# Second attention of a fused transformer block: rotary projection, sine differences and value products rearranged

## The edit

The projection by the turned weights goes (`wb` shrinks from 896 to 512 columns). The sine term is instead taken from the same projection, and multiplied by a turned random matrix `r_turned`, so that all three groups use two matmuls per tile, and `rope` with its GpSimd additions goes. All four differences are VectorE's. The bias of the values is added by a matmul into PSUM, the factor -2/NE moves into the constants of the ordering matmul, and VectorE's products read the values from PSUM; GpSimd's read the copy in SBUF. In the second tile VectorE takes six of the eight key heads, GpSimd two, and the pair sum of GpSimd goes there. The residual of the other tile is made in one VectorE addition, after the first spread.

```diff
+            dve.scalar_tensor_tensor(out=r_turned[:], in0=vec[:, V_R_TURNED:V_R_TURNED + NE].unsqueeze(1).broadcast_to([P, HG, NE]), scalar=float(1.0 / (2.0 * np.pi)),
+                                     in1=cst2[:, C2_TURNED_E:C2_ALL].rearrange("p (h e) -> p h e", e=NE), op0=ALU.mult, op1=ALU.mult).then_inc(s["r_block"], 1)
...
-        K_DVE, K_POOL = [(0, 2), (4, 6)], [(2, 4), (6, HKV)]
+        K_DVE, K_POOL = [[(0, 2), (4, 6)], [(0, 2), (4, 6), (6, HKV)]], [[(2, 4), (6, HKV)], [(2, 4)]]
...
         # GpSimd
-                pool.tensor_tensor(rope[:, f, :], q_cos[:, f, :], q_sin[:, f, :], ALU.add).then_inc(s["rope_pool"], 1)
-            differences(pool, 1, *K_HALVES[1]).then_inc(s["diff_pool"], 1)
-            pool.tensor_tensor(v_b[:], v_b[:], v_bias[:].unsqueeze(1).broadcast_to([P, 2, P]), ALU.add).then_inc(s["v_b"], 1)
...
-            pool_products(2)
-            pool_products(3)
-            pair_sum(1)
+            pool_products(1, 0)
...
         # VectorE
             def rotated_sin(f):
-                dve.scalar_tensor_tensor(out=q_sin[:, f, :], in0=QK[f][:, OWN:2 * OWN], scalar=vec[:, V_BROT + f:V_BROT + f + 1],
+                dve.scalar_tensor_tensor(out=q_sin[:, f, :], in0=QK[f][:, 0:OWN], scalar=vec[:, V_BQ + f:V_BQ + f + 1],
...
+                products(dve, t, *K_DVE[t][i], V_OUT[:, t * P:(t + 1) * P]).then_inc(s["prod_dve"], 1)
...
             differ(0, 1)
+            hidden_rest(dve, "0o", 1)
             differ(1, 0)
-            hidden_rest(dve, "0o", 1)
+            differ(1, 1)
...
             mixed_products(1, 1)
-            dve.tensor_tensor(x2[:, 2, :], T[0][:, 0:D], xbias[:, 2, :], ALU.add).then_inc(s["x2_oth"], 1)
+            mixed_products(1, 2)
...
+                if t == 0:
+                    dve.tensor_tensor(xres[:, 0, :], T[0][:, 0:D], xbias[:, 2, :], ALU.add).then_inc(s["x2_oth"], 1)
...
         # TensorE
-                return tok(V_OUT[:, t * P:(t + 1) * P], xT_hi, xT_lo, tile(t), wb_hi, wb_lo, 6 * P, 7 * P)
+                pe.matmul(V_OUT[:, t * P:(t + 1) * P], cst[:, C_BLOCK:C_BLOCK + P], v_bias[:], start=True, stop=False)
+                return tok(V_OUT[:, t * P:(t + 1) * P], xT_hi, xT_lo, tile(t), wb_hi, wb_lo, 3 * P, 4 * P, first=False)
...
+                for i, (term, r) in enumerate(((q_cos, r_block), (q_sin, r_turned))):
+                    pe.wait_ge(s["rope_parts"], 2 * f + 1 + i)
+                    for t in range(2):
+                        ins = pe.matmul(FEATURES[t][:, f * 64:(f + 1) * 64], term[:, f, t * P:(t + 1) * P], r[:].rearrange("p h e -> p (h e)"),
...
-                    feat(QK[f][:, 0:OWN], wb_hi, wb_lo, f * P, slice(0, OWN))
-                    feat(QK[f][:, OWN:2 * OWN], wb_hi, wb_lo, (3 + f) * P, slice(0, OWN)).then_inc(s["qk_b"], 1)
+                    feat(QK[f][:, 0:OWN], wb_hi, wb_lo, f * P, slice(0, OWN)).then_inc(s["qk_b"], 1)
```

More of the change, by code:

```diff
@@ L58 @@
 C2_COS, C2_SIN, C2_BLOCK_E = 0, OWN, 2 * OWN
-C2_ALL = C2_BLOCK_E + HG * NE
-V_BQK, V_BUP, V_BQ, V_BROT, V_SLOPE, V_SLOPE_COL, V_R = 0, 4, 12, 15, 18, 34, 36
-V_ALL = V_R + NE
+C2_TURNED_E = C2_BLOCK_E + HG * NE
+C2_ALL = C2_TURNED_E + HG * NE
+V_BQK, V_BUP, V_BQ, V_SLOPE, V_SLOPE_COL, V_R = 0, 4, 12, 15, 31, 33
+V_R_TURNED = V_R + NE
+V_ALL = V_R_TURNED + NE
 W_BV, W_BOUT, W_BDN, W_BO, W_BVB = 0, D, 2 * D, 3 * D, 4 * D
@@ L79 @@
 BIAS_COLS = HT // 2 * P
-WB = 2 * (D + P) + P
+WB = D + 2 * P
 def orders(half):
@@ L114, in shape_constants @@
     place = p[:, None] % HD == np.arange(HD)[None, :]
-    c[:, C_PLACE:C_PLACE + HD] = place
-    c[:, C_PLACE + 3 * HD:C_PLACE + 4 * HD] = place
+    c[:, C_PLACE:C_PLACE + HD] = -2.0 / NE * place
+    c[:, C_PLACE + 3 * HD:C_PLACE + 4 * HD] = -2.0 / NE * place
     for first, rows in ((0, (R_UP + 2 * RANK, R_DN + RANK)), (1, (R_UP + RANK, R_DN + 2 * RANK))):
@@ L132, in shape_constants @@
     c2[:, C2_COS:C2_COS + OWN] = np.cos(ang)
-    c2[:, C2_SIN:C2_SIN + OWN] = np.where((p % HD < NE)[:, None], -np.sin(ang), np.sin(ang))
-    c2[:, C2_BLOCK_E:] = p[:, None] // HD == np.arange(HG * NE)[None, :] // NE
+    c2[:, C2_SIN:C2_SIN + OWN] = np.sin(ang)
+    block_e = p[:, None] // HD == np.arange(HG * NE)[None, :] // NE
+    c2[:, C2_BLOCK_E:C2_TURNED_E] = block_e
+    c2[:, C2_TURNED_E:] = np.where((p % HD < NE)[:, None], 1.0, -1.0) * block_e
     return c, c2
@@ L167, in hybrid_block @@
         out_f, out_hi, out_lo = sb("out_f", [P, KT, D]), sb("out_hi", [P, KT, D], F32R), sb("out_lo", [P, KT, D], F32R)
-        wb_f, wb_hi, wb_lo = sb("wb_f", [P, KT, WB]), sb("wb_hi", [P, KT, WB], F32R), sb("wb_lo", [P, KT, WB], F32R)
-        qkv_f, qkv_hi, qkv_lo = (t[:, :, 0:3 * D] for t in (wb_f, wb_hi, wb_lo))
+        qkv_f, qkv_hi, qkv_lo = sb("qkv_f", [P, KT, 3 * D]), sb("qkv_hi", [P, KT, 3 * D], F32R), sb("qkv_lo", [P, KT, 3 * D], F32R)
+        wb_f, wb_hi, wb_lo = (t[:, :, 0:WB] for t in (qkv_f, qkv_hi, qkv_lo))
         wo_f, wo_hi, wo_lo = out_f, out_hi, out_lo
@@ L190, in hybrid_block @@
         q_decay, k_decay, blk_decay = sb("q_decay", [P, KT, P]), sb("k_decay", [P, H]), sb("blk_decay", [P, KT])
-        r_block = sb("r_block", [P, HG, NE])
+        r_block, r_turned = sb("r_block", [P, HG, NE]), sb("r_turned", [P, HG, NE])
         with nc.sbuf_tensor("xin", [P, SLOTS + 1, D], F32) as xin:
@@ L220, in hybrid_block @@
         x2, xres, v_b = carve(sb("after", [P, HT * NQ]), (3, D), (2, D), (2, P))
-        rope, = carve(qT[:].rearrange("p g n -> p (g n)"), (2, OWN))
         q_cos, q_sin, mix = carve(up_f[:].rearrange("p k n -> p (k n)"), (3, OWN), (3, OWN), (2, HKV * H))
@@ L238, in hybrid_block @@
                   "scores_ready probs_ready pv_done o_ready o_hi o_lo attn_out xb0 xb1 xb2 xb3 x1_ready x2_ready x2_oth "
-                  "qk_b v_b_proj v_b rope_parts rope_pool q_sq squares_ready p_ready v_bias v_moved norm_chain norm_sq norm_root phase_chain phase_ready diff_dve diff_pool sin_ready sq_sin "
+                  "qk_b v_b_proj rope_parts q_sq squares_ready p_ready v_bias v_moved norm_chain norm_sq norm_root phase_chain phase_ready diff_dve sin_ready sq_sin "
                   "mix_sums mix_ready prod_dve prod_pool prod_pair otr_ready spread_dve spread_act mixed_ready mixed_hi mixed_lo attn_b_out y_ready").split():
@@ L278, in hybrid_block @@
         SPREAD_ACT = 3
-        WARM_START, WARM_PHASES, WARM_LAST = 2, 2, 13
-        K_DVE, K_POOL = [(0, 2), (4, 6)], [(2, 4), (6, HKV)]
+        WARM_START, WARM_PHASES, WARM_LAST = 2, 3, 13
+        K_DVE, K_POOL = [[(0, 2), (4, 6)], [(0, 2), (4, 6), (6, HKV)]], [[(2, 4), (6, HKV)], [(2, 4)]]
         K_HALVES = [(0, HKV // 2), (HKV // 2, HKV)]
@@ L286, in mix_of, with products @@
             return mix[:, t, :].rearrange("p (k h) -> p k h", k=HKV)[:, k0:k1]
-        def products(e, t, k0, k1):
+        def products(e, t, k0, k1, values):
             n = k1 - k0
@@ L292, in products @@
                                    mix_of(t, k0, k1).unsqueeze(3).broadcast_to([P, n, H, HD]),
-                                   v_b[:, t, :].rearrange("p (k d) -> p k d", k=HKV)[:, k0:k1].unsqueeze(2).broadcast_to([P, n, H, HD]),
+                                   values.rearrange("p (k d) -> p k d", k=HKV)[:, k0:k1].unsqueeze(2).broadcast_to([P, n, H, HD]),
                                    ALU.mult)
@@ L368, in _ @@
             sp.wait_ge(s["qkv_lo"], 6)
-            sp.dma_start(wb_f[:], wb).then_inc(s["wb_in"], 16)
+            sp.dma_start(wb_f, wb).then_inc(s["wb_in"], 16)
             sp.dma_start(cst2[:], table2).then_inc(s["table2_in"], 16)
@@ L464, in _ @@
             bias_to(1, xbias[:, 2:3, :], xn[:, 3:4, :], W_BDN)
+            pool.wait_ge(s["xb1"], 2)
+            pool.tensor_tensor(xbias[:, 2, :], xbias[:, 2, :], row[:, W_BO:W_BO + D], ALU.add).then_inc(s["xb1"], 1)
             pool.wait_ge(s["wo_hi"], 1)
             pool.tensor_tensor(wo_lo[:], wo_f[:], low(wo_hi[:]), ALU.subtract).then_inc(s["wo_lo"], 1)
-            for f in range(2):
-                pool.wait_ge(s["rope_parts"], 2 * f + 2)
-                pool.tensor_tensor(rope[:, f, :], q_cos[:, f, :], q_sin[:, f, :], ALU.add).then_inc(s["rope_pool"], 1)
             pool.wait_ge(s["moved_in0"], 16)
@@ L474, in _, with pool_products @@
             pool.tensor_tensor(xres[:, 1, :], xres[:, 1, :], row[:, W_BO:W_BO + D], ALU.add).then_inc(s["xb2"], 1)
[L475 to L486, removed]
-            differences(pool, 1, *K_HALVES[1]).then_inc(s["diff_pool"], 1)
-            pool.wait_ge(s["v_bias"], 1)
-            pool.wait_ge(s["v_moved"], 1)
-            pool.tensor_tensor(v_b[:], v_b[:], v_bias[:].unsqueeze(1).broadcast_to([P, 2, P]), ALU.add).then_inc(s["v_b"], 1)
-            pool_products(0)
-            pool_products(1)
-            pair_sum(0)
-            pool_products(2)
-            pool_products(3)
-            pair_sum(1)
-            pool.wait_ge(s["x2_oth"], 1)
-            pool.tensor_tensor(xres[:, 0, :], x2[:, 2, :], row[:, W_BO:W_BO + D], ALU.add).then_inc(s["xb2"], 1)
```

(88 more changed lines are left out.)

## What the kernel has to compute

```python
q = (x @ Wq.T + bq)   # 16 heads of 16; k and v: 8 heads of 16
q = q * cos + _rotate_half(q) * sin        # k likewise
k, v = jnp.repeat(k, 2, axis=heads), jnp.repeat(v, 2, axis=heads)
def _softmax_kernel(x, R):                 # R: 8 x 16
    x = x / jnp.maximum(norm(x), 1e-06)
    p = jnp.einsum('...d,ed->...e', x, R)
    return concat([sin(p), cos(p)]) / sqrt(16)
kv  = jnp.einsum('bhsf,bhsd->bsfd', kp, v)     # sums over heads, per token
out = jnp.einsum('bhsf,bsfd->bhsd', qp, kv)
x = x + out.reshape(b, s, 256) @ Wo.T + bo
```

## The kernel as it stood

| | before |
|---|---|
| median of 3 runs | 118.17 us |
| profiled execution, its own time | 118.01 us |
| its span on the slowest core | 115.8 us |
| TensorE busy | 102.6 us (89%) |
| VectorE busy | 78.5 us (68%) |
| ScalarE busy | 55.5 us (48%) |
| GpSimd busy | 50.8 us (44%) |
| chain that ended last, by engine | PE 66%, DVE 24%, DMA 4% |

### Profiler output for the unedited kernel

How to read it: one execution, slowest core, us unless ns; L and a number is a source line. 1 busy time by engine, 2 the same in 40 slices (tenths; PEclk the granted TensorE clock), 3 DMA queues, 4 the chain that set the end, 5 groups by cost and what they waited for, 6 DMA issues and landing times.

```text
span 115.8 us, 2148 instructions; the slowest of 8 cores (114.5 to 115.8 us)
## 1 busy us (share of the span) xinstructions
PE 102.6 (89%) x834; PEld 85.8 (74%) x834; DVE 78.5 (68%) x182; ACT 55.5 (48%) x121; POOL 50.8 (44%) x46
## 2 busy tenths in 40 slices
PE   0934999999979999899999999996787999999990
PEld 0302986996425766499999999996776969799990
DVE  0299364769999888995476854589999656744211
ACT  5035699999942453555223143259903535223200
POOL 7008910980946996445990302406686700000000
PEclk9996569999999999999999999999999999999999
DMA  4999999970000100000000200000000000000011
GB/s 88 225 257 304 311 277 290 340 263 24 3 0 0 54 36 6 0 0 6 0 0 0 45 0 6 0 0 0 0 6 3 0 0 6 0 0 0 0 45 45
DMA packets 2761, 7.64 MB, mean 66 GB/s; under 512 B 448, under 2 KB 1088, under 8 KB 2496
## 3 DMA queue, kind: packets, MB, share of 16 engines
q1 hardware_dynamic: 2608, 7.45, 21.4%
q10 hardware_dynamic: 144, 0.07, 0.2%
HBM read 7.12 MB, written 0.26 MB: 64 GB/s over the span
## 4 chain that ended last, share of the span: by engine, by line
PE 66%; DVE 24%; DMA 4%; issue 3%; ACT 1%; DVEq 0%
PE bank L1052 9%; PE bank L1054 9%; PE bank L1053 9%; PE bank L1208 4%; DMA xin<-x 4%; DVE attending L275 3%; PE bank L1092 3%; PE bank L1163 3%; PE bank L1392 3%; DVE v_pad L302 3%; PE bank L1067 3%; DVE xn L710 2%; PE bank L1223 2%; PE bank L1087 2%; PE bank L1279 2%
## 5 line engine op out<-in xcount | busy, mean ns | idle before, releaser
L1052 PE MATMUL bank<-dn_hi,h_hi 128*128 128x256 f32 x40 | 11.5, 288 | 1.8 <-DVE h_lows L342 1.8
L1208 PE MATMUL bank<-q_heads,kT 128*128 128x512 f32 x24 | 12.1, 605 | 0.7 <-DVE attending L275 0.7
L342 DVE SCALAR_TENSOR_TENSOR h_lows<-bank,h_hi 128x512 fp32r<-128x512 f32 x10 | 6.8, 688 | 6.7 <-ACT h_hi L611 6.7
L1053 PE MATMUL bank<-dn_hi,h_lows 128*128 128x256 f32 x40 | 11.3, 282 | 0.0
L1054 PE MATMUL bank<-dn_lo,h_hi 128*128 128x256 f32 x40 | 11.3, 281 | 0.0
L611 ACT ACTIVATE h_hi<-bank 128x512 fp32r<-128x512 f32 x10 | 6.0, 599 | 10.9 <-PE bank L1054 9.1
L1052 PE MATMUL bank<-xT_hi,up_hi 128*128 128x256 f32 (+1 forms) x36 | 10.1, 281 | 0.0
L1053 PE MATMUL bank<-xT_hi,up_lo 128*128 128x256 f32 (+1 forms) x36 | 10.0, 279 | 0.0
L1054 PE MATMUL bank<-xT_lo,up_hi 128*128 128x256 f32 (+1 forms) x36 | 10.0, 279 | 0.0
L1052 PEld LDWEIGHTS bank<-dn_hi,h_hi 128*128 128x128 f32 x40 | 7.5, 189 | 2.0 <-DVE h_lows L342 2.0
L408 POOL TENSOR_TENSOR decay<-decay,cst 128x1024 f32<-128x1024 f32 x2 | 4.8, 2392 | 8.6 <-ACT decay L544 8.6
(11 more groups left out here) (204 smaller groups left out, 311.7 us busy)
## 6 DMA issues: line engine op xcount, KB each, us to landing
up_f<-up_q SPq DMA_DIRECT2D x1, 1024.0 KB, 13.1
dn_f<-dn_q SPq DMA_DIRECT2D x1, 1024.0 KB, 17.2
wb_f<-wb SPq DMA_DIRECT2D x1, 896.0 KB, 13.4
wb_f<-wqkv SPq DMA_DIRECT2D x2, 384.0 KB, 6.7
attending<-lora SPq DMA_DIRECT2D x1, 768.0 KB, 10.2
row<-rows SPq DMA_DIRECT2D x1, 576.0 KB, 13.8
xin<-x SPq DMA_DIRECT2D x2, 256.0 KB, 4.3
cst<-table SPq DMA_DIRECT2D x1, 372.5 KB, 8.4
```

Of the source, the lines that this page charges most:

```text
L342: dve.scalar_tensor_tensor(out=dst, in0=ps, scalar=0.0, in1=low(h_hi[:, ms, cols_]), op0=ALU.max, op1=ALU.subtract).then_inc(s[f"h_lo{k}"], 1)
L1052: pe.matmul(ps, a_hi, b_hi, start=start, stop=False)
L1053: pe.matmul(ps, a_lo, b_hi, start=False, stop=False)
L1208: pe.matmul(S[i % 2][:, :], slot_keys(kT[:, g, :], sl), q_heads[:, g, h0:h0 + nh, QSLICE[sl]], start=True, stop=True).then_inc(s["scores_r ...
```

## Forecast, written ahead of the run

The prediction took TensorE's projections, then VectorE's rotations, to bound the start of the phases, and VectorE the rest; 2.2 + 1.8, about 4.0 us, gave 114.1 us, 113.0 to 115.7 in 8 of 10 cases.

## On the chip

The edit cost 1.3% of the run time.

The changed kernel takes 120.22 us (median of 4 runs, 119.52 to 122.20) where the kernel before, run beside it, takes 118.28 (117.94 to 119.23): a ratio of 1.0134, interval 1.0085 to 1.0184. It is slower. One of the four runs, the one of 122.20 us, counts as slow, and the ratio leaves it out. The profiled execution took 120.05 us.

A forecast was written before the change was run, and what follows sets the result against it.

The forecast's parts named there:

- two stretches of the second attention: Projections bound by TensorE until 76.6 us, then VectorE's work to the spreads near 93.9 us; forecast to lose 2.2 and 1.8 us.
- the way to the other side: GpSimd's products and VectorE's PSUM operands delay each other, six products take 1.3 us each, TensorE's clock falls: 119.6 us.
- start the phases 2.2 us earlier: End of projections: 18 fewer matmuls save 2.1 us, and VectorE's norm chain begins near 72.4 instead of 74.60 us.
- the new bound: VectorE's six rotations of about 0.4 us, starting near 70.3 us, were to set when the norm chain begins.
- the added random features and the bias: TensorE's extra work in the projections, about 0.9 and 0.4 us, claimed to fall partly where TensorE waits for rotations.
- The VectorE stretch: VectorE's work from the norm chain to the spreads' end near 93.9 us, claimed to shrink by 1.8 us.
- Its two mechanisms: Differences without GpSimd take some 0.65 us each; products reading PSUM are no longer stretched from 0.7 to 1.15 to 1.23 us.
- nearly even: VectorE's differences: a pair of 2.37 us becomes three of some 0.65 us, so almost no time is gained.
- a wait of 0.9: VectorE's wait of 0.9 us for GpSimd's late pair sum, claimed to be gone.
- the small additions ahead of the products: Small waits and slowed additions in VectorE's stretch, about 0.5 us claimed to be gone.

## Afterwards

### Why the prediction was wrong

The forecast was 114.1 us, from two stretches of the second attention that were to lose 4.0 us together; measured were 120.22 us, where the kernel before took 118.28 beside it.

**The main cause: on one or two of the eight cores TensorE's clock falls to half.** The change took 18 matmuls of 256 columns out of the projections. What is left on TensorE there from 71 us on is narrow, squares of 8 columns and random features of 64. On the core that set the time the granted clock fell to 0.50 (1.2 GHz) at 72.8 us and stayed there until 86.4; it took 27.7 us from the first projection to the start of the last spread (67.75 to 95.46) where an undisturbed core took 22.4 (67.62 to 90.06), and ended at 118.2 us where the others ended at 112.8 to 114.0. With the projection dropped alone the fall came too, on at least one core in each of ten executions, and the kernel took 118.77 us where before took 117.78; with the rest of the change alone it took 116.82. With six wide matmuls of unread work put back behind the third projection no core of 32 fell behind, and the kernel took 115.97 us, beside the same 117.78. The fall is thus the work of the dropped projections, and it turned a gain of about 2 us (1.8 with the six put back) into a loss.

The Trainium skill, "TensorE: Matmul & The Clock Gate", section "What's actually happening", names the two rates, 1.2 and 2.4 GHz, and says that activity is what holds the clock up; the trace agrees with the rates, since matmuls of 128 columns followed one another every 0.21 us behind the fall and every 0.11 us on the other cores. The table of that section of the Trainium skill puts the fall behind idleness. The trace before agrees in part: on all eight cores TensorE waited 1.8 us near 80 us, and on two of them the clock then fell, on core 1 at 81.5 us. The trace after does not: TensorE's rows show one wait of 0.33 us, at 69.4 us, and then unbroken work up to the fall, and with six wide matmuls put back that wait stood there and nothing fell. There the measurement decides.

**What the forecast said of the clock.** It named a falling clock only as part of the way to the other side, with a time of 119.6 us and a chance of 0.02 for slower, and put it into longer idle gaps beside products that GpSimd slows. The products were not slowed (and VectorE has five, where the forecast counted six), and the clock fell while TensorE worked without a break. That 119.6 lies near the measured 120.22 is luck. The step that failed is to count a removed matmul only as time saved on TensorE's queue: the core that fell took 5.3 us longer than the others from the first projection to the last spread.

**The projections were to start the phases 2.2 us earlier.** The phases are VectorE's rows that turn the finished random features into phases, the first of its stretch. From the first projection to them core 6, whose clock was full there in both kernels, took 8.37 us before and 7.94 after, 0.43 us less; the other undisturbed cores lie within 0.04 us of these. The time of the wide matmuls did shrink by 2.0 us (4.44 to 2.46 on core 6). But the forecast took VectorE's rotations for the new bound and let the added random features and the bias fall into TensorE's waits, and of those only 0.33 us was there. TensorE stayed the bound: eight more records of random features (0.9 us) and the bias of the first values (0.2 us) stood in its queue in full, and the squares took 0.1 us more. VectorE had rotated in time and waited 0.69 us for the last squares, queued behind features of the first group, and 1.02 us for the last features. TensorE's work did shrink, but VectorE never became the bound, and the gain was a fifth of the forecast's 2.2 us.

**The VectorE stretch was to lose 1.8 us.** From the phases to the start of the last spread undisturbed cores took 14.50 us in place of 16.30, 1.80 less. Its two mechanisms came as forecast: differences 0.64 us each once GpSimd keeps out, and products 0.68 to 0.69 us beside GpSimd's own, where two of four took 1.23 before. The Trainium skill, "SBUF — State Buffer", section "Who interferes with whom", says that a VectorE instruction with two SBUF inputs contends with a GpSimd instruction that reads SBUF and one with at most one such input, outside the modes that use two ports, does not; these rows agree. The forecast read the products of 0.7 us as running alone. They ran beside GpSimd's too, but had started 0.04 us ahead of them (VectorE at 82.75 us), and then GpSimd's took the longer time; where GpSimd's had started first, VectorE's at 84.93 us took 1.23. GpSimd's rows in the kernel before:

```profile
82.79 1.57 POOL L291 TENSOR_TENSOR decay<-up_f,after 128x512 f32<-128x512 f32 x1 [0.97 <-DVE up_f L988]
84.56 1.05 POOL L291 TENSOR_TENSOR decay<-up_f,after 128x512 f32<-128x512 f32 x1 [0.19 <-DVE up_f L988]
```

That the sum came out is in part luck. Counted from start to start of VectorE's rows on core 6, the differences, which the forecast called nearly even, saved 0.5 us (2.90 for three to 2.42 for four); the products saved 0.5 (3.53 for four to 3.00 for five), as forecast; the residual and the spreads, where a wait of 0.9 was to go, 0.5 (3.66 to 3.13); the small additions ahead of the products 0.25 (1.47 to 1.22), where 0.5 was put down. With this part of the change alone the stretch lost the same 1.8 us on all eight cores, and the kernel took 116.82 us, 1.0 less than the 117.78 beside it.

Without the fall the sum would have been 0.4 + 1.8, about 2.2 us of the 4.0 forecast. The six matmuls that hold the clock cost 0.7 us of the stretch to the phases, more than the 0.4 that it had lost, so with them the gain is VectorE's. In the profiled executions the undisturbed cores ended 1.6 us sooner (median 113.2 against 114.8), since their projections began 0.6 us later (median 68.0 against 67.4). With the eighteen or the six matmuls put back, kernels that are the changed one up to there, they began at 67.1 and 67.55 us, so this time varies between executions; what sets it is not shown.

**What stays open.** Why one or two cores fall and the others, with the same work, don't, no run here shows. The same section of the Trainium skill, in "TensorE: Matmul & The Clock Gate", says that the watch on TensorE's activity runs freely and doesn't start with the kernel; that would choose cores by chance, but it is not shown here. Nor was it tried whether fewer than six wide matmuls, another place, or as much narrow work would hold the clock: that what was put back holds it is shown, that its width does is not. With VectorE's part alone the cores took 23.06 to 23.10 us from the first projection to the last spread, and with the six put back 23.14 to 23.15, yet the kernels took 116.82 and 115.97 us; what makes that difference outside this stretch is not shown.

### What to carry to other kernels

A matmul that is removed as needless may have been holding TensorE's clock up: after dropping wide matmuls, look at the granted clock of every core, not only at the slices of one, and at what kind of work is left where they stood. On a program of many cores the metric is the slowest, so a fall on one core of eight is paid in full: each of the four executions of the changed kernel had one, and 5 us were lost there against 2 gained. Both kernels already put unread matmuls (`keep_busy`) ahead of the sums over key heads, and the change makes them three in place of two, but on the core that fell they start at 86.9 us, when the clock is back (86.5), so there they could not hold it. And keep the part of a change that pays without the risk: VectorE's part, with its own differences and the values read from PSUM, paid by itself, 116.82 us against 117.78.

### What was not expected of the hardware

The clock can fall while TensorE's rows show work without a break, and it stayed at half for 13.6 us though TensorE was busy in every record of that time (4.20 of 4.20, 5.00 of 5.00 and 4.40 of 4.40 us).

The kernel before has falls too, which cost nothing. Core 1 of its profiled execution (from and to, length of the stretch, TensorE's busy time and count, granted clock, DMA share, GB/s):

```profile
79.00:80.00 1.00, 0.00 (x0) 1.00 0.00 0
80.00:81.00 1.00, 0.24 (x2) 1.00 0.00 0
81.00:82.00 1.00, 1.00 (x8) 0.75 0.00 0
82.00:83.00 1.00, 1.00 (x7) 0.50 0.00 0
```

TensorE stood still for more than a microsecond, the clock fell at 81.5 us and was back before 85, and this core ended at 114.7 us, among the sooner ones: from the first projection to the last spread it took 24.63 us, where the cores whose clock was full there took 24.63 to 24.67. VectorE set the pace there. A fall costs what TensorE has of the path while it lasts: nothing there, 2.2 us with the projection dropped alone, where a wait of 1.8 us took part of it up, and 5 us in the changed kernel, where TensorE had 0.45 us of waiting left between 77 and 82 us on core 6.
